# Two late expert blocks placed in the output norm's stretch, and the shared expert's second products inside the second attention on two pairs of score banks

## The diff under test

Rounds 1 to 6: the transposes and both products of blocks 8 and 9 move in `phase_a` to the place right after c's attention output is ready, ahead of the projection pair 1; GpSimd turns projection pair 0 before, not after, the scale of c's output norm. All rounds: the shared expert's second products move from the start of `early_blocks` into steps 1 to 4 of `c_main`, and the addition that begins step b's sum goes from block 4 to exponential 12. Bank 2 is thereby taken in `c_main`, so scores use two pairs (3-4, 5-6) and weighted values banks 0 and 7. The tiles move accordingly: the blocks' hidden tile has two places.

```
--- before.py
+++ after.py
@@ -198,9 +198,10 @@
         hid = [hid0,
                nc.alloc_sbuf_tensor_at("hid1", [P, NF, T], F32, offset=r_p[0] + 16384),
                nc.alloc_sbuf_tensor_at("hid2", [P, NF, T], F32, offset=r_h[0])]
-        rhs = [nc.alloc_sbuf_tensor_at("rh", [P, 2, T], F32, offset=r_q[1] - 16384),
+        rhs = [nc.alloc_sbuf_tensor_at("rh", [P, 2, T], F32, offset=r_q[1] - 8192),
                nc.alloc_sbuf_tensor_at("rh_last", [P, 2, T], F32, offset=r_p[0] + 16384)]
-        hidb = nc.alloc_sbuf_tensor_at("hidb", [P, 4, NF, P], F32, offset=r_t[1] - 8192)
+        hidbs = [nc.alloc_sbuf_tensor_at("hidb0", [P, 4, NF, P], F32, offset=r_h[0]),
+                 nc.alloc_sbuf_tensor_at("hidb1", [P, 4, NF, P], F32, offset=r_t[1] - 8192)]
         xb = nc.alloc_sbuf_tensor_at("xb", [P, BLOCKS, C], F32, offset=r_p[0] + 16384)
         b1x = nc.alloc_sbuf_tensor_at("b1x", [P, EXTRA, NF], F32, offset=r_p[0] + 16384 + 512 * BLOCKS)
         yb = nc.alloc_sbuf_tensor_at("yb", [P, 8, C], F32, offset=r_q[1] - 16384)
@@ -333,6 +334,10 @@
                 return hid[e % 2]
             return hid[1 if e % 2 == 0 else 2 if b < NSEQ - 2 else 0]
+        def hidb_of(i, n):
+
+            return hidbs[n >= EARLY and i < NSEQ - 1]
+
         def acc_of(k, b):
             return wo[:, 0:NB, :] if ending(k, b) else acc[:]
@@ -350,7 +355,7 @@
         def xt_bank(k, b):
             if k == "a":
-                return 5
+                return 1 if b >= 2 else 5
             return YBANK if k == "c" and b < NSEQ - 1 else SBANK
         def xt_tile(k, b):
@@ -669,7 +674,6 @@
             def phase_a(a, d, i):
-                a_rope(a, 0, 1)
                 norm_scale("di", d)
                 a_rope(a, 1, 1 + NG)
                 routing("d", d)
@@ -709,6 +713,7 @@
             for i in range(1, NSEQ - 1):
                 phase_b(i, i - 2 if i > 1 else None)
                 norm_scale("ai", i + 1)
+                a_rope(i + 1, 0, 1)
                 norm_scale("co", i - 1)
                 phase_a(i + 1, i - 1, i)
                 bridge(i + 1)
@@ -943,31 +948,29 @@
                 def scores(w):
                     hg, kb, gp = w // 8, (w // 2) % 4, w % 2
-                    if w >= 3:
-                        pe.wait_ge(c_exp, 32 * b + w - 2)
+                    if w >= 2:
+                        pe.wait_ge(c_exp, 32 * b + w - 1)
                     if w == 0:
                         pe.wait_ge(c_mrow, b + 1)
                     if w == 1:
-                        pe.wait_ge(f_acc["b"], E0 + 2 + b)
+                        pe.wait_ge(k_ev, PAIRS * b + (EARLY // 2 if b + 1 < NSEQ - 1 else PAIRS))
                     for g in range(2):
                         rows = slice(64 * gp + 32 * g, 64 * gp + 32 * g + 32)
-                        pe.matmul(ps[:, 2 * (w % 3) + g, :], kst[rows, hg, kb * P:kb * P + P], qst[rows, hg, :],
+                        pe.matmul(ps[:, 3 + 2 * (w % 2) + g, :], kst[rows, hg, kb * P:kb * P + P], qst[rows, hg, :],
                                   start=True, stop=False)
                     for g in range(2):
                         rows = slice(64 * gp + 32 * g, 64 * gp + 32 * g + 32)
-                        last = pe.matmul(ps[:, 2 * (w % 3) + g, :], turn[rows, hg, :], mrow[rows, :],
+                        last = pe.matmul(ps[:, 3 + 2 * (w % 2) + g, :], turn[rows, hg, :], mrow[rows, :],
                                          start=False, stop=True)
                     last.then_inc(c_s2, 1)
                 def weighted_values(y):
                     hg, kb = y // 4, y % 4
                     pe.wait_ge(c_exp, 32 * b + 2 * y + 2)
-                    if y == 0:
-                        pe.wait_ge(k_ev, PAIRS * b + (EARLY // 2 if b + 1 < NSEQ - 1 else PAIRS))
                     if kb == 0 and hg >= 2:
                         pe.wait_ge(c_z, 4 * b + hg - 1)
                     for g in range(4):
-                        last = pe.matmul(ps[32 * g:32 * g + D1 + 1, 6 + hg % 2, :], vs[:, kb, 4 * hg + g, :],
+                        last = pe.matmul(ps[32 * g:32 * g + D1 + 1, 7 * (hg % 2), :], vs[:, kb, 4 * hg + g, :],
                                          pt1[:, (2 * y + g // 2) % 4, g % 2, :],
                                          start=(kb == 0), stop=(kb == NB - 1), skip_group_check=True)
                     last.then_inc(c_pv, 1)
@@ -977,10 +980,14 @@
                         scores(2 * y)
                         scores(2 * y + 1)
                     if y == 16 and following is not None:
-                        pe.wait_ge(c_exp, 32 * b + 30)
+                        pe.wait_ge(c_z, 4 * b + 3)
                         to_channels(*following)
                     if y >= 1:
                         weighted_values(y - 1)
+                    if 1 <= y <= NB:
+                        shared_down(b + 1, y - 1)
+                if following is not None:
+                    pe.wait_ge(f_acc["b"], E0 + 2 + b)
             def c_out(b):
                 pe.wait_ge(c_z, 4 * b + 4)
@@ -1107,8 +1114,10 @@
                 pe.wait_ge(k_g, BLOCKS * (i - 1) + n + 1)
                 if n >= 4 and n % 2 == 0:
                     pe.wait_ge(k_ev, PAIRS * (i - 1) + n // 2 - 1)
+                if n == EARLY + 2 and i < NSEQ - 1:
+                    pe.wait_ge(a_prod, 5 * (i + 1) + 3)
                 for f in range(NF):
-                    last = pe.matmul(ps[:, 6 + n // 2 % 2, n % 2 * P:n % 2 * P + P], hidb[:, n % 4, f, :],
+                    last = pe.matmul(ps[:, 6 + n // 2 % 2, n % 2 * P:n % 2 * P + P], hidb_of(i, n)[:, n % 4, f, :],
                                      f0w2[:, row, f, :] if j is None else w2x[j % 6][:, f, :],
                                      start=(f == 0), stop=(f == NF - 1))
                 last.then_inc(k_y, 1)
@@ -1126,8 +1135,6 @@
                 block_turn(i, 0)
                 c_turn(i - 1)
-                for t in range(NB):
-                    shared_down(i, t)
                 block_up(i, 0)
                 block_up(i, 1)
                 blocks_from(i, 0, limit, limit)
@@ -1201,21 +1208,30 @@
             def phase_a(a, d, i):
                 pe.wait_ge(c_att, d + 1)
+                block_turn(i, 2)
+                block_up(i, EARLY)
+                block_up(i, EARLY + 1)
+                block_down(i, EARLY)
+                block_down(i, EARLY + 1)
                 a_pair(a, 1)
+                to_channels("d", d)
+                pe.wait_ge(k_ev, PAIRS * (i - 1) + EARLY // 2 + 1)
                 a_pair(a, 2)
-                to_channels("d", d)
                 d_router(d, a)
                 a_pair(a, 3)
                 d_logits_half(d, 0)
-                pe.wait_ge(a_prod, 5 * a + 3)
-                block_turn(i, 2)
+                pe.wait_ge(a_prod, 5 * a + 2)
+                block_up(i, EARLY + 2)
                 d_logits_half(d, 1)
-                block_up(i, EARLY)
-                block_up(i, EARLY + 1)
+                block_up(i, EARLY + 3)
                 a_pair(a, NG)
-                blocks_from(i, EARLY, BLOCKS - 2, BLOCKS)
+                block_turn(i, 3)
+                for n in range(EARLY + 2, BLOCKS - 2):
+                    block_down(i, n)
+                    block_up(i, n + 2)
                 a_scores(a, 0)
-                blocks_from(i, BLOCKS - 2, BLOCKS, BLOCKS)
+                for n in range(BLOCKS - 2, BLOCKS):
+                    block_down(i, n)
                 a_main(a, "x", i)
             def bridge(a, d):
@@ -1473,8 +1489,10 @@
                     act.wait_ge(c_s2, 32 * b + w + 1)
                     if w >= 4:
                         act.wait_ge(c_pv, 16 * b + (w - 4) // 2 + 1)
-                    bank = 2 * (w % 3)
+                    bank = 3 + 2 * (w % 2)
                     act.activation(pt1[:, w % 4], ps[:, bank:bank + 2, :], ACT.Exp, scale=SC1).then_inc(c_exp, 1)
+                    if w == 12:
+                        shared_sum(b + 1)
             def piece(k, b, what, e, m):
                 g = FFN[k]
@@ -1545,13 +1563,15 @@
             def block_gelu(i, n):
                 row, j = block_of(n)
-                if n == 0:
+                if n == 0 and i >= 2:
+                    act.wait_ge(f_y["d"], E1 * (i - 2) + E1)
+                if n == EARLY and i < NSEQ - 1:
                     act.wait_ge(f_y["b"], E0 + 1 + i)
                 if n == 1:
                     act.wait_ge(s_b1x, 16 * EXTRA * i)
                 act.wait_ge(k_h, BLOCKS * (i - 1) + n + 1)
                 for f in range(NF):
-                    ins = act.activation(hidb[:, n % 4, f, :], ps[:, 4 + n % 2, f * P:f * P + P], ACT.Gelu_apprx_tanh,
+                    ins = act.activation(hidb_of(i, n)[:, n % 4, f, :], ps[:, 4 + n % 2, f * P:f * P + P], ACT.Gelu_apprx_tanh,
                                          bias=f0b1[:, row, f:f + 1] if j is None else b1x[:, j, f:f + 1])
                 ins.then_inc(k_g, 1)
@@ -1561,8 +1581,6 @@
```

(23 more changed lines are left out.)

15 lines of the change are left out of this document (5 added, 10 removed).

## What the kernel has to compute

```
x = x + _layernorm(_L0_attn_ref(_layernorm(x)))   # a: causal, 16 heads of 64, 4 key heads, rotary
x = x + _layernorm(_L0_ffn_ref(_layernorm(x)))    # b: shared expert + top 2 of 8 experts, width 512
x = x + _layernorm(_L1_attn_ref(_layernorm(x)))   # c: 16 heads of 8, no mask
x = x + _layernorm(_L1_ffn_ref(_layernorm(x)))    # d: top 2 of 4 experts, exact gelu, own router MLP

def _L0_ffn_ref(...):
    comb = ...                                     # top-2 weights of the softmax of the router
    shared_out = _ffn(xf, shared_w1, shared_b1, shared_w2, shared_b2)   # gelu(x @ w1.T + b1) @ w2.T + b2
    acc += we[:, None] * _ffn(xf, w1, b1, w2, b2)  # for each of the 8 experts
    return shared_out + acc
```

## The kernel as it stood

| what | value |
|---|---|
| median time of 3 runs | 2046.04 us (2044.27 to 2048.5) |
| the profiled execution's own time | 2046.53 us |
| its span | 2044.7 us |
| PE busy | 1823.8 us (89%) |
| DVE busy | 1280.7 us (63%) |
| ACT busy | 1130.2 us (55%) |
| POOL busy | 469.8 us (23%) |
| chain that ended last | PE 52%, DVE 22%, ACT 8%, issue 7%, DMA 5% |

### Profiler output for the unedited kernel

How to read it: one execution, slowest core, us unless ns; L and a number is a source line. 1 busy time by engine, 2 the same in 40 slices (tenths; PEclk the granted TensorE clock), 3 DMA queues, 4 the chain that set the end, 5 groups by cost and what they waited for, 6 DMA issues and landing times.

```text
span 2044.7 us, 32696 instructions
## 1 busy us (share of the span) xinstructions
PE 1823.8 (89%) x11819; PEld 1171.5 (57%) x11819; DVE 1280.7 (63%) x3103; ACT 1130.2 (55%) x2391; POOL 469.8 (23%) x802
## 2 busy tenths in 40 slices
PE   4999978989998999988999899998999899998997
PEld 2757654466662765646755566546656276572535
DVE  5872866189654777357782786828956477833643
ACT  2834740857336763567537575276733676357352
POOL 4030021042302413033130422205230241302001
PEclk7999985989999998999999999999999999998889
DMA  6725002062120803016020440306121080210000
GB/s 174 262 77 156 1 6 92 22 195 53 40 82 19 231 1 98 27 62 185 6 92 27 141 106 7 97 22 206 41 67 54 19 231 1 92 36 11 1 1 11
DMA packets 94971, 155.90 MB, mean 76 GB/s; under 512 B 19117, under 2 KB 42170, under 8 KB 94298
## 3 DMA queue, kind: packets, MB, share of 16 engines
q1 hardware_dynamic: 89498, 141.61, 23.2%
q0 software_dynamic: 5312, 12.20, 2.0%
HBM read 98.19 MB, written 55.57 MB: 75 GB/s over the span
## 4 chain that ended last, share of the span: by engine, by line
PE 52%; DVE 22%; ACT 8%; issue 7%; DMA 5%; POOL 3%; SPq 3%; POOLq 0%; DVEq 0%; ACTq 0%
PE ps L1010 7%; PE ps L1000 6%; DVE nm L1858 5%; ACT pt L1477 4%; DMA rotated<-lo 4%; PE ps L820 4%; PE ps L829 3%; DVE nm L1797 3%; DVE pb L1806 3%; PE ps L839 3%; PE ps L970 3%; PE ps L928 3%; PE ps L1111 3%; PE ps L1100 2%; PE ps L1042 2%
## 5 line engine op out<-in xcount | busy, mean ns | idle before, releaser
L1437 ACT ACTIVATE pb<-ps,nm 128x128 f32<-128x128 f32 (+3 forms) x512 | 267.8, 530 | 129.9 <-DVE nm L1797 129.0
L527 POOL TENSOR_SCALAR rstd<-mv 128x2 f32<-128x2 f32 x128 | 28.3, 221 | 1216.5 <-DVE mv L1725 1214.1
L1858 DVE TENSOR_REDUCE nm<-ps 128x2 f32<-128x1024 f32 x224 | 261.3, 1218 | 34.9 <-PE ps L928 34.8
L1797 DVE TENSOR_REDUCE nm<-ps 128x1 f32<-128x128 f32 (+3 forms) x512 | 231.0, 484 | 42.1 <-PE ps L806 41.8
L1487 ACT ACTIVATE hid<-ps,f1b 128x512 f32<-128x512 f32 x128 | 86.9, 684 | 228.8 <-PE ps L1000 226.2
L1477 ACT ACTIVATE pt<-ps 128x1024 f32<-128x1024 f32 x224 | 209.8, 1023 | 2.8 <-PE ps L958 2.8
L820 PE MATMUL ps<-ident,pb 128*128 128x128 f32 x1280 | 172.4, 283 | 25.4 <-DVE pb L1806 22.8
L805 PE MATMUL ps<-ks,qs 128*128 128x128 f32 (+3 forms) x512 | 183.5, 371 | 0.0
L820 PEld LDWEIGHTS ps<-ident,pb 128*128 128x128 f32 x1280 | 142.9, 144 | 62.5 <-DVE pb L1806 51.6
L1806 DVE TENSOR_SCALAR pb<-pb,rsum 128x128 f32<-128x128 f32 (+3 forms) x512 | 164.9, 386 | 4.5
L806 PE MATMUL ps<-ks,qs 128*128 128x128 f32 (+3 forms) x512 | 167.7, 328 | 0.0
(11 more groups left out here) (257 smaller groups left out, 3582.1 us busy)
## 6 DMA issues: line engine op xcount, KB each, us to landing
qs<-rotated SPq DMA_DIRECT2D x96, 256.0 KB, 7.4
rotated<-hi SPq DMA_DIRECT2D x40, 512.0 KB, 3.6
rotated<-lo SPq DMA_DIRECT2D x40, 512.0 KB, 4.4
w1x<-f0w SPq DMA_DIRECT2D x49, 256.0 KB, 4.4
w2x<-f0w SPq DMA_DIRECT2D x49, 256.0 KB, 5.0
ks<-rotated SPq DMA_DIRECT2D x64, 192.0 KB, 5.4
qs<-rotated SPq DMA_DIRECT2D x64, 128.0 KB, 3.1
xb<-sent SPq DMA_DIRECT2D x7, 960.0 KB, 5.5
```

Source lines behind the costliest of these rows:

```text
L1437: act.activation(pb[:, h % 2, SEG[i]:SEG[i] + n], ps[:, u % 4, 0:n], ACT.Exp, bias=nm[:, u % 8:u % 8 + 1], accum_out=sums[:, h % 2, i:i + ...
L1797: dve.tensor_reduce(nm[:, u % 8:u % 8 + 1], ps[:, u % 4, 0:P * (u % NB + 1)], AX_X, ALU.max, negate=True).then_inc(a_nm, 1)
L1858: dve.tensor_reduce(nm1[:, i, 2 * gp:2 * gp + 2, hq], ps[:, 2 * gp:2 * gp + 2, :], AX_X, ALU.max, negate=True).then_inc(c_nm, 1)
```

## A guess before measuring

The prediction took TensorE as the limit for most of the touched stretches, with VectorE capping the gain. Adding 9 us lost in the second attention and subtracting 20 us gained at the output norm, 2046 + 9 - 20 = 2035 us, range 2018 to 2053.

## Measured

Slower: a run takes 0.76% more time than it did.

The changed kernel takes 2060.23 us (median of 6 runs, 2047.39 to 2067.63) against 2045.15 us before (6 runs, 2038.22 to 2051.65). The ratio is 1.0076, 95% interval 1.004 to 1.0112: slower, by 15 us, where 11 us less had been forecast. The profiled execution took 2060.34 us, its span is 2058.5 us.

What follows compares the result with a forecast made beforehand.

Steps and rivals of the forecast that it cites:

- The insertion of the shared products: Second attention: the moved second products of the shared expert cost all of the 6.0 us they free in early blocks.
- The price of two pairs: Second attention: lost overlap from tighter handover, plus the 0.6 us addition on ScalarE, costs 1.3 us a round, 9 us.
- The gain behind the attention output: Output norm: filling TensorE's wait and turning pair 0 earlier gains 3.3 us in each of 6 rounds, 20 us.
- VectorE caps it: Just behind the output norm: VectorE, busy 11.6 of 12 us, and not TensorE, limits the gain.
- the estimate: Output norm: the two blocks' products take 3.6 us, as 32 similar matmuls, and fit TensorE's 4.22 us wait.
- The clock: Output norm: filling the wait should keep up the clock, 0.53 before, when the router's products took 3.78 us.
- The rival told with the forecast: Only 1 us a round gained behind attention, 2.5 us lost in it on two pairs: 2057 us; slower given 0.21.

Runs made afterwards that it cites:

- Two reorderings: Kernel before, three pairs kept, weighted values moved between a step's two score sets: first try 2062.30 us (TensorE order unchanged), second, using step y-2's values, 2045.67 us.

## Looking back

### Why the prediction was wrong

The forecast was 2035 us, from 9 us lost in the second attention and 20 us gained behind it. The time was 2060 us. The main cause of the slower kernel is the missing third pair of score banks: with it put back (the shared products and the weighted values in other banks, the rest of the change kept) the kernel took 2020.6 us instead of 2060.2, and each attention 35.8 us instead of 39.3. These 3.5 us in 7 rounds are 24.5 of the 40 us; about 3 were a stretch of low clock, and some 10 lie in stages that the banks do not touch and stay open.

**The insertion of the shared products (the shared expert's second products, put into the second attention) costs what it frees: right.** It was taken that the attention grows by all of the 6.0 us by which the early blocks shrink. With three pairs the attention grew from 30.0 to 35.8 us and the stage ahead of it shrank from 23.3 to 17.3. The pauses of 1.2 us that ScalarE has in the steps with shared products look like the loss, but they are there in the kernel that takes 2020.6 us too.

**The price of two pairs, 1.3 us a round: the step that failed most.** It was mis-sized by a factor of 2.5: the changed kernel loses 3.3 us a round beyond the moved products (attention 9.3 us longer, early blocks 6.0 shorter), 23 us in 7 rounds and not 9. Against the kernel with the third pair back it is 3.5 us. Two pairs alone in the kernel before cost 4.6 us a round at full clock and took it to 2085.3 us. The forecast read TensorE's 28.9 busy of 32 us as slack to be filled and priced the lost pair as a tighter handover between engines. But TensorE's busy time itself depends on the banks. The kernel before has four score products in one piece of 0.5 us, two on the lower and two on the upper half of the partitions:

```profile
861.75 0.51 PE L954 MATMUL ps<-qst,kst 32*128 32x512 f32 x4
862.09 0.41 PE L958 MATMUL ps<-mrow,turn 32*128 32x512 f32 x4
862.69 1.05 PE L970 MATMUL ps<-pt,vs 128*9 128x512 f32 x8 [0.19 <-ACT pt L1477]
863.66 0.51 PE L954 MATMUL ps<-qst,kst 32*128 32x512 f32 x4
...
865.50 0.51 PE L954 MATMUL ps<-qst,kst 32*128 32x512 f32 x4
```

With two pairs, once the shared products are through, they come in twos, as here in the changed kernel's TensorE timeline:

```profile
878.85 0.50 PE L959 MATMUL ps<-qst,kst 32*128 32x512 f32 x2
879.19 0.40 PE L963 MATMUL ps<-mrow,turn 32*128 32x512 f32 x2
879.56 0.50 PE L959 MATMUL ps<-qst,kst 32*128 32x512 f32 x2
879.90 0.39 PE L963 MATMUL ps<-mrow,turn 32*128 32x512 f32 x2
880.22 1.05 PE L973 MATMUL ps<-pt,vs 128*9 128x512 f32 x8
881.19 0.50 PE L959 MATMUL ps<-qst,kst 32*128 32x512 f32 x2
```

One step is 2.34 us here (878.85 to 881.19) and the next, whose second set begins 0.43 us behind the first, 2.06; the two take 4.40, where the kernel before does two in 3.75 (861.75 to 865.50). The same number of products then holds TensorE 38.4 us in the attention, against 33.0 with the third pair. ScalarE, in pieces of four exponentials, waits for each:

```profile
873.16 4.00 ACT L1493 ACTIVATE pt<-ps 128x1024 f32<-128x1024 f32 x4 [0.40 <-PE ps L963]
877.57 4.00 ACT L1493 ACTIVATE pt<-ps 128x1024 f32<-128x1024 f32 x4 [0.40 <-PE ps L963]
```

That losing the side by side running has a price of its own was shown by forcing both sets onto the same partitions with three pairs kept, in a kernel that leaves out the scores of half of the heads and computes the others twice: 33.0 us instead of 30.0, with TensorE busy for 32.6 of them. The Trainium skill, in "TensorE: Matmul & The Clock Gate", Part 3 on packing small matmuls, says that products with a short contraction run concurrently when their operands lie on different groups of 32 partitions; these rows agree, four products in 0.5 us against twos of 0.5 and 0.4. How the 4.6 us of two pairs alone divide between the lost side by side running and the waits for a free bank was not separated. With two pairs alone the sets were apart in every second step only: they took 1.57 us there, of which 0.91 passed before the second began, and 0.88 us in the steps between. Two reorderings meant to settle it left sets side by side.

**The gain behind the attention output, 3.3 us a round: right in kind, too large.** From the attention output to the first maximum of the next attention it was 2.6 us (37.0 to 34.4), but the following stage was 0.9 us longer, so 1.7 us a round lasted, 10 us and not 20. With this part of the change alone the kernel took 2035.2 us, 0.5% less than before. Single rounds of that following stage spread from 77.0 to 81.1 us in one trace, so the size is rough. Counted up to the next transposes of the score maxima, the gain is 1.5 us in this trace, 2.3 with this part alone, 2.6 with the third pair put back, and 3.4 in the kernel that has GpSimd's new order alone and no block moved.

**Why the gain is small.** It was said that VectorE caps it. The traces bear that out, though no run made VectorE's part shorter to test it. VectorE's products of projection pair 1 and pair 4 start at 903.56 and 919.47 us before, 905.34 and 921.24 after: 15.9 us from one to the other both times, whatever TensorE has to do in it. First the kernel before, then the changed one.

```profile
903.56 1.22 DVE L1783 TENSOR_TENSOR prods<-ps,turns 128x1024 f32<-128x1024 f32 x1
...
919.47 1.22 DVE L1783 TENSOR_TENSOR prods<-ps,turns 128x1024 f32<-128x1024 f32 x1
```

```profile
905.34 1.22 DVE L1806 TENSOR_TENSOR prods<-ps,turns 128x1024 f32<-128x1024 f32 x1
...
921.24 1.22 DVE L1806 TENSOR_TENSOR prods<-ps,turns 128x1024 f32<-128x1024 f32 x1
```

What moved this chain forward is the norm's scaling, 0.60 us in place of 2.51, and that came from GpSimd's new order. With that order alone, no block moved, attention output to first maximum was 1.9 us shorter, and the kernel took 2031.3 us in the median (interval of the ratio 0.9921 to 1.0003). The blocks that filled TensorE's wait of 4.2 us gave another 0.5 to 0.7 us up to the first maximum, and no lasting gain shows in the runs. Their products did fit the wait, though they took 2.05 and 2.19 us and not 3.6 together; at the mean of the 96 TensorE instructions from 911 to 923 us, the estimate would have been 4.0.

**The clock.** It was forecast to stay up behind the filled wait, and it did: 1.00 instead of 0.53, the router's products 1.88 us instead of 3.78. On an engine that is not the limit there, this bought little: with GpSimd's order alone the router's products still took 3.78 us in five of six rounds, and 1.9 of the 2.6 us were gained. And the idle time came back later: TensorE waited 2.92 us for ScalarE, which waited for GpSimd's last pair, and then ran at 0.51 from 931 to 938 us, under the first products of the next attention. That fits the 0.9 us by which the stage behind it is longer. Two further kernels bear it out: with GpSimd's order alone the mean clock from first maximum to projection was 0.99 and the stage took 78.4 us; with the two blocks moved as well it was 0.95 and 80.1 us, and TensorE waited 2.9 us around its start in every round instead of some 1.2. That is one trace of each.

The rival told with the forecast, 2.5 us lost and 1 us gained a round for 2057 us, came within 3 us of the time, in part by luck: its loss of 17 us and its gain of 6 were both too small, against 23 and 10.

### What to carry to other kernels

When small products on different parts of the partitions run side by side, the number of PSUM banks that are free at once can decide how long they take: before giving a bank away, look whether products that stand in one piece in the timeline will still be released together. Busy time of TensorE is not a fixed amount of work that fits into its idle time. And look for the wait's owner one engine further: filling TensorE's wait for a norm moved nothing that VectorE's chain did not allow, while one GpSimd instruction pair out of VectorE's way brought the next stage nearly 2 us closer.

### What the runs showed of the hardware

- VectorE and GpSimd get in each other's way. Two scalings of 128x128 on VectorE took 2.51 us beside GpSimd's two 128x512 additions (the kernel before, at 897 us), and 0.60 us with GpSimd idle (the changed kernel, where the additions are done earlier, at 900.6 us). The Trainium skill, "SBUF — State Buffer", section "Who interferes with whom", says that a VectorE instruction in a two-port mode, which `tensor_scalar` can enter, and one of GpSimd contend for a shared port pair, and that whoever issues first holds it for its whole instruction while the other is blocked. The row agrees, since the scaling ended at 899.5 us, just when GpSimd's additions did (899.4).
- The granted clock falls in some rounds and not in others under the same instructions. With an instruction order on TensorE identical to that of the kernel before, the early blocks took 23.3 us in some rounds at 1.00 and 29.0 in others, of which 16 us were at 0.56 to 0.58, and that single run took 2062.3 us where the kernel before took 2037 to 2053. Differences of under 1% between two traces of this kernel are best read from stages at equal clock.
